# Small tables on another DMA queue, adapter tables ahead of the weights, weight splits moved off GpSimd, and the MLP's high half made by ScalarE

## The chip, the cores and the metric

One Trainium2 chip, one core. The metric is device time in microseconds (us) for one launch. Five engines run side by side: TensorE (PE, its weight loads are PEld), VectorE (DVE), ScalarE (ACT), GpSimd (POOL), and SyncE (SP), which here only issues DMAs. Each engine executes its own instructions in the order they are written, and semaphores tie them together.

## The reference

x holds 32 sequences of 128 tokens with 512 features. Four residual layers follow each other, all conditioned on one small number per sequence:

```python
# L0: masked attention pooling
attn_in = tanh(x @ W1 + b1); scores = attn_in @ v
mask = l <= j | l >= j | l != j, by prompt type
x = x + (softmax(where(mask, scores, -1e30)) @ x) / count(mask)
# L1: adapter of 8 profiles, all its tables picked by profile id
z = relu(x @ down_w[p] + down_b[p]); y = x + z @ up_w[p] + up_b[p]
x = x + (y - mean(y)) * rsqrt(var(y) + 1e-5) * ln_g[p] + ln_b[p]
# L2: Laplacian over features and over tokens, and a logistic term
x = x + zX * lap_x(x) + zY * lap_y(x) + zR * x * (1 - x)
# L3: MLP, 512 -> 2048 -> 384 shared + 128 of one of 8 experts
h = gelu(x @ W1 + b1)
x = x + concat(h @ W2 + b2, h @ We[e] + be[e])
```

Everything is fp32.

## The kernel before, in words

**Precision.** An fp32 product is made of three faster ones: every operand is split into a high half, which is the operand rounded to the type fp32r, and a low half, which is what the rounding left. The products are high x high, high x low, low x high. So each weight needs two operations before it can be used: a cast on ScalarE (high) and a subtraction on another engine (low).

**Steps and slots.** Two sequences form a pair; a pair's 256 tokens are processed together. Each engine's program is a sequence of calls step(p, front, mlp). A step with mlp=True runs the MLP of pair p in 16 slots t = 0 to 15, one for each 128 columns of the hidden layer, and between them, in fixed slots, pieces of the "front" (layers L0 to L2) of pair p+1. The dictionary STEADY says which piece stands in which slot. step(-1, True, False) is the opening: only the front of pair 0, in 26 slots by the dictionary OPENING. step(0, True, True) is the first step with an MLP ("step 0"). Then come 14 steps alike and the last, which has no front. The order of the work on each engine is therefore written out by hand: within a slot first the MLP's operations, then the front's pieces, then splits.

**The MLP's inner chain.** In slot t PE computes h[t] = x3T x w1[:, t] with 12 matmuls (mlp_in, L808) into one half of PSUM's h_ps; ScalarE applies Gelu in place (L500); VectorE casts that to h_hi (L687) and subtracts to h_lo (L689). In slot t+1, after its own mlp_in and front piece, PE runs mlp_out(t) (L825), which needs both halves. h_hi and h_lo have two buffers each, so the writer of slot t waits for mlp_out(t-2).

**The front's chain for a pair.** Hidden layer of L0 (L867, in later steps the split form L860), Tanh (L506), scores (L875), softmax (L694 to L510, Exp has a table of its own on ScalarE), pooling (L840 to L844), x1 (L719), transposition (L833), adapter down (L902), up, y (L727), statistics, reciprocal root on POOL (L464), norm (L738, L742), x2 (L748), Laplacian (L921, L923, L751, L756, L761, L765), transposition (L833) and its split x3T_hi (L570), x3T_lo (L780). POOL also adds the up bias (L456) and the norm bias (L461) once x1 is there, makes the neighbour sum (L467) and the part of the residual with the MLP's output bias (L447, L448). In the opening a wait of POOL for the up bias stands ahead of its reciprocal root.

**Loads.** SP issues every DMA, in program order. It begins with the halves of L0's weight and of xT (transposed x), then the small tables: cols (biases, v), pt (prompt types), idx (profiles and experts), then x. After idx has landed it reads indices (index) and issues loads whose source depends on them: the first adapter's tables (load_biases, load_down, load_up), weights 0 and 1 (load_weights(0): four DMAs, 1.2 MB), the second adapter's tables, weights 2 and 3, and so on. load_weights(g) brings w1, w2 and two experts' columns for slots 2g and 2g+1. In the opening groups 2 to 4 are issued at EARLY_LOAD, and groups 5 to 7 in step 0 at LATE_LOAD. The second adapter's biases and gain lie for the moment in the places of weights 13 to 15 (tables).

**Weight splits.** EARLY_AT and LATE_AT say in which slot of the opening and of step 0 which weight is split. ScalarE does both casts (split_weights_hi, L484 for w1 and L485 for the 128x640 slice w2e), VectorE the subtraction for w1 (split_w1_lo, L626), POOL that for w2e (split_w2_lo, L431). Later steps split only the experts' columns (L489 on ScalarE, L639 on VectorE).

Of the kernel before, what the change touches and what calls it, by code (L numbers as in the profile page):

```python
# [24 lines left out]
F32 = mybir.dt.float32  # L25
# [7 lines left out]
P = 128  # L33
# [29 lines left out]
EARLY_AT = {10: 0, 12: 1, 15: 2, 17: 3, 20: 4, 22: 5}  # L63
LATE_LOAD = {1: 5, 5: 6, 6: 7}
LATE_AT = {0: 6, 2: 7, 3: 8, 4: 9, 5: 10, 6: 11, 7: 12, 8: 13, 9: 14, 10: 15}
# [17 lines left out]
def build(nc, x, xT, pt, prof, zXYR, expert, l0_w1, cols_src, dw, db, uw, ub, lng, lnb,  # L83
          w1, w2, b2, we, be, out):
    with ExitStack() as ctx:
# [100 lines left out]
        def h_slot(t):  # L186
            return h_ps[t % 2][:, 0:TOK]
# [50 lines left out]
        def _(sp):  # L238
# [19 lines left out]
            def load_up_weights(e, j, k):  # L258
                sp.dma_start(adapter(k)[1], uw[bass.ds(e, 1)].rearrange("a p n -> p (a n)")).then_inc(uw_in[j], 16)
# [105 lines left out]
            sp.dma_start(cols[:, :], cols_src).then_inc(cols_in, 16)  # L365
            sp.dma_start(pt_i[:, :], pt.rearrange("a n -> (a n)").partition_broadcast(P)).then_inc(pt_in, 16)
            sp.dma_start(idx[:, 0, :], prof).then_inc(idx_in, 16)
            sp.dma_start(idx[:, 1, :], expert).then_inc(idx_in, 16)
# [10 lines left out]
            load_weights(0, es_first)  # L379
            load_down(e_second, 1, 1)  # L380
            load_up_weights(e_second, 1, 1)
            load_gain(e_first, 0, 0)
            load_biases(e_second, 1, 1)
            load_gain(e_second, 1, 1)
            load_weights(1, es_first)
# [13 lines left out]
        def _(pool):  # L399
# [29 lines left out]
            def split_w2_lo(w):  # L429
                pool.wait_ge(w2_hi_made, w + 1)  # L430
                pool.tensor_tensor(w2e_lo[:, w, :], w2e_raw[:, w, :], w2e_hi[:, w, :].bitcast(F32),  # L431
                                   ALU.subtract).then_inc(w2_lo_made, 1)

            def step(p, front, mlp):
                s = p + 1
                at = STEADY if mlp else OPENING
                first = isinstance(p, int) and p == 0
                for t in range(HC if mlp else OPENING_SLOTS):
# [29 lines left out]
                    if front and not mlp and t in EARLY_AT:  # L468
                        split_w2_lo(EARLY_AT[t])
                    if first and t in LATE_AT:  # L470
                        split_w2_lo(LATE_AT[t])

# [8 lines left out]
        def _(act):  # L481
# [9 lines left out]
            def step(p, front, mlp):  # L491
# [4 lines left out]
                for t in range(HC if mlp else OPENING_SLOTS):  # L496
                    if mlp:
                        n = HC * p + t
                        act.wait_ge(h_done, n + 1)
                        act.activation(h_slot(t), h_slot(t), ACT.Gelu, bias=b1_sb[:, t:t + 1]).then_inc(gelu_made, 1)  # L500
# [70 lines left out]

            act.wait_ge(masks_made, 5)
# [11 lines left out]
        def _(dve):  # L584
# [38 lines left out]
            def split_w1_lo(w):  # L623
                part = slice(w * P, (w + 1) * P)
                dve.wait_ge(w1_hi_made, w + 1)
                dve.tensor_tensor(w1_lo[:, :, part], w1_raw[:, :, part], w1_hi[:, :, part].bitcast(F32),  # L626
                                  ALU.subtract).then_inc(w1_lo_made, 1)

# [27 lines left out]
            def step(p, front, mlp):  # L656
# [4 lines left out]
                for t in range(HC if mlp else OPENING_SLOTS):  # L661
# [20 lines left out]
                    if mlp:  # L682
                        n = HC * p + t
                        dve.wait_ge(gelu_made, n + 1)
                        if not (first and t < 2):
                            dve.wait_ge(out_done, n - 1)
                        dve.tensor_copy(h_hi[:, t % 2, :], h_slot(t)).then_inc(h_hi_made, 1)  # L687
                        dve.wait_ge(h_hi_made, n + 1)
                        dve.tensor_tensor(h_lo[:, t % 2, :], h_slot(t), h_hi[:, t % 2, :].bitcast(F32),  # L689
                                          ALU.subtract).then_inc(h_lo_made, 1)  # L690
# [79 lines left out]
                    if front and not mlp and t in EARLY_AT:  # L770
                        split_w1_lo(EARLY_AT[t])
                    if first and t in LATE_AT:
                        split_w1_lo(LATE_AT[t])
# [223 lines left out]
```

## Time and profile before

| | |
|---|---|
| time, three runs | 928.87, 929.20, 929.42 us; median 929.2 us |
| profiled execution | span 928.2 us from first to last instruction; the profile gives no other time for it |
| PE busy | 887.6 us (96%) |
| DVE busy | 692.9 us (75%) |
| ACT busy | 406.3 us (44%) |
| POOL busy | 226.6 us (24%) |
| mean granted TensorE clock | 0.98 of full speed |

The busy times are of the whole span. In the profile's strip of 40 slices PE is busy in five tenths of the first slice, one tenth of the second, and eight or more of nearly all others. "Busy" for PE is a modelled figure: the ends of pipelined matmuls are computed. A row of the timeline gives start, duration, engine, line, operation, output and inputs, and in brackets how long the engine had been idle before it and what released it.

### The profile page before, as it was taken

How to read it: one execution, taken by the hardware profiler on the slowest of the kernel's cores; microseconds unless marked ns; L12 is line 12 of the kernel's file. 1: busy time of each engine (PE TensorE's matmuls, PEld its weight loads, DVE VectorE, ACT ScalarE, POOL GpSimd, SP SyncE). 2: the span in 40 equal slices, each digit the busy share in tenths (PEclk: the TensorE clock that was granted, in tenths of full speed). 3: DMA queues.
4: the chain of work that ended last, by engine and by line, in shares of the span. 5: the costliest groups of instructions: out<-in, count | busy, mean ns of one | idle time of the engine just before them, and what ended most of it. 6: DMA issues, size and time to landing. Idle time of an engine off the chain costs nothing.

```text
span 928.2 us, 18778 instructions
## 1 busy us (share of the span) xinstructions
PE 887.6 (96%) x5624; PEld 799.2 (86%) x5624; DVE 692.9 (75%) x1514; ACT 406.3 (44%) x824; POOL 226.6 (24%) x226
## 2 busy tenths in 40 slices
PE   5198899999999999999999999999999999999998
PEld 3087799999989999999999999999999999999987
DVE  5879868779586876958687696877769687776833
ACT  3455454434445443444544345354534535353321
POOL 2727222131312213131221303122120312212110
PEclk8679999999999999999999999999999999999999
DMA  7927425244352533524252343426335342623100
GB/s 221 316 69 207 129 81 161 89 114 146 85 158 75 157 96 105 156 85 157 69 164 93 100 156 92 147 73 167 94 93 161 96 140 80 158 96 93 59 19 23
DMA packets 139144, 110.92 MB, mean 120 GB/s; under 512 B 13556, under 2 KB 114548, under 8 KB 139124
## 3 DMA queue, kind: packets, MB, share of 16 engines
q1 hardware_dynamic: 139124, 110.69, 40.8%
q8 instruction: 8, 0.13, 0.1%
q14 instruction: 12, 0.10, 0.0%
HBM read 102.26 MB, written 8.39 MB: 119 GB/s over the span
## 4 chain that ended last, share of the span: by engine, by line
PE 89%; DVE 4%; issue 2%; SPq 2%; DMA 1%; POOL 1%; ACT 1%; DVEq 0%; POOLq 0%
PE h_ps L808 38%; PE acc L825 36%; PE small L902 3%; PE sc L860 2%; PE turn L833 2%; PE wide L842 1%; PE wide L840 1%; PE wide L844 1%; PE wide L923 1%; PE wide L921 1%; PE wide L833 1%; PE sc L875 1%; DMA w2e_raw<-in_we 1%; DVE w_lo L626 1%; DMA w2e_raw<-in_ub 1%
## 5 line engine op out<-in xcount | busy, mean ns | idle before, releaser
L500 ACT ACTIVATE h_ps<-h_ps,cols 128x256 f32<-128x256 f32 x256 | 114.7, 448 | 430.0 <-PE h_ps L808 429.8
L687 DVE CAST h_hi<-h_ps 128x256 fp32r<-128x256 f32 x256 | 108.6, 424 | 183.9 <-ACT h_ps L500 178.6
L825 PE MATMUL acc<-w2e_hi,h_hi 128*128 128x512 f32 x512 | 212.5, 415 | 0.1
L825 PE MATMUL acc<-w2e_lo,h_hi 128*128 128x512 f32 x512 | 201.3, 393 | 0.0
L825 PE MATMUL acc<-w2e_hi,h_lo 128*128 128x512 f32 x512 | 200.7, 392 | 0.0
L808 PEld LDWEIGHTS h_ps<-x3T_hi,w_hi 128*128 128x128 f32 x1024 | 156.7, 190 | 21.1 <-DVE w_lo L626 1.1
L808 PE MATMUL h_ps<-x3T_lo,w_hi 128*128 128x256 f32 x1024 | 165.3, 284 | 0.0
L808 PE MATMUL h_ps<-x3T_hi,w_lo 128*128 128x256 f32 x1024 | 165.1, 284 | 0.0
L808 PE MATMUL h_ps<-x3T_hi,w_hi 128*128 128x256 f32 x1024 | 164.3, 283 | 0.8 <-DVE w_lo L626 0.8
L808 PEld LDWEIGHTS h_ps<-x3T_lo,w_hi 128*128 128x128 f32 x1024 | 141.8, 192 | 0.0
L808 PEld LDWEIGHTS h_ps<-x3T_hi,w_lo 128*128 128x128 f32 x1024 | 141.6, 192 | 0.0
L825 PEld LDWEIGHTS acc<-w2e_hi,h_lo 128*128 128x128 f32 x512 | 96.3, 188 | 22.3
L689 DVE TENSOR_TENSOR h_lo<-h_ps,h_hi 128x256 fp32r<-128x256 f32 x256 | 108.7, 424 | 8.8
L825 PEld LDWEIGHTS acc<-w2e_hi,h_hi 128*128 128x128 f32 x512 | 96.7, 189 | 16.1 <-DVE h_lo L689 0.5
L825 PEld LDWEIGHTS acc<-w2e_lo,h_hi 128*128 128x128 f32 x512 | 96.9, 189 | 14.5
L456 POOL TENSOR_TENSOR ya<-xt,ub_sb 128x512 f32<-128x512 f32 x31 | 49.5, 1596 | 194.9 <-DVE xt L719 194.9
L447 POOL TENSOR_TENSOR res<-x,b_sb 128x384 f32<-128x384 f32 x32 | 38.8, 1211 | 234.4 <-DMA out_x<-res 234.4
L639 DVE TENSOR_TENSOR w2e_lo<-w2e_raw,w2e_hi 128x512 fp32r<-128x512 f32 x120 | 83.1, 692 | 2.1 <-ACT w2e_hi L489 1.9
L489 ACT CAST w2e_hi<-w2e_raw 128x512 fp32r<-128x512 f32 x120 | 73.5, 612 | 0.0
L467 POOL TENSOR_TENSOR ya<-xt 128x510 f32<-128x510 f32 x32 | 33.2, 1036 | 159.9 <-DVE xt L748 159.9
L631 DVE TENSOR_TENSOR scratch<-xt,scratch 128x512 fp32r<-128x512 f32 x64 | 46.9, 732 | 3.6 <-ACT scratch L518 3.6
L461 POOL TENSOR_TENSOR x<-xt,lnb_sb 128x512 f32<-128x512 f32 x31 | 40.8, 1316 | 0.0
(135 smaller groups left out, 1132.0 us busy)
## 6 DMA issues: line engine op xcount, KB each, us to landing
w2e_raw<-in_we SPq DMA_DIRECT2D x256, 128.0 KB, 2.4
xt<-in_x SPq DMA_DIRECT2D x16, 512.0 KB, 3.5
out_x<-res SPq DMA_DIRECT2D x32, 256.0 KB, 2.1
ub_sb<-in_ub SPq DMA_DIRECT2D x31, 256.0 KB, 4.0
lnb_sb<-in_lnb SPq DMA_DIRECT2D x31, 256.0 KB, 5.4
dw_sb<-in_dw SPq DMA_DIRECT2D x31, 256.0 KB, 3.4
uw_sb<-in_uw SPq DMA_DIRECT2D x31, 256.0 KB, 4.9
lng_sb<-in_lng SPq DMA_DIRECT2D x31, 256.0 KB, 3.9
```

The costliest lines, as they stand in the source:

```text
L447: pool.tensor_tensor(res[:, j, 0:SH], x3[:, j, 0:SH], b2_sb[:, :], ALU.add).then_inc(res_made, 1)
L456: pool.tensor_tensor(ya[:, j, :], xt[:, j, :], tables(k)[0], ALU.add).then_inc(xb_made, 1)
L461: pool.tensor_tensor(x3[:, j, :], xt[:, j, :], tables(k)[1], ALU.add).then_inc(xb_made, 1)
L467: pool.tensor_tensor(ya[:, j, 1:D - 1], xt[:, j, 0:D - 2], xt[:, j, 2:D], ALU.add).then_inc(nb_made, 1)
L489: act.copy(experts_of(w2e_hi, c), experts_of(w2e_raw, c)).then_inc(e_hi_made, 1)
L500: act.activation(h_slot(t), h_slot(t), ACT.Gelu, bias=b1_sb[:, t:t + 1]).then_inc(gelu_made, 1)
L631: dve.tensor_tensor(wide_lo[j], source, wide_hi[j].bitcast(F32), ALU.subtract).then_inc(wide_lo_made[j], 1)
L639: dve.tensor_tensor(experts_of(w2e_lo, c), experts_of(w2e_raw, c), experts_of(w2e_hi, c).bitcast(F32), ALU.subtract).then_inc(e_lo_made, 1)
L687: dve.tensor_copy(h_hi[:, t % 2, :], h_slot(t)).then_inc(h_hi_made, 1)
L689: dve.tensor_tensor(h_lo[:, t % 2, :], h_slot(t), h_hi[:, t % 2, :].bitcast(F32), ALU.subtract).then_inc(h_lo_made, 1)
L808: last = pe.matmul(h_slot(t), w[:, c, t * P:(t + 1) * P], v[:, c, :], start=(c == 0 and i == 0), stop=(c == DC - 1 and i == 2))
L825: last = pe.matmul(acc[j][:, :], v[:, t % 2, j * P:(j + 1) * P], w[:, t, cols], start=(t == 0 and i == 0), stop=(t == HC - 1 and i == 2))
```

## The change: what it does

1. The four small tables (cols, pt, and the two rows of idx) are issued on ScalarE's DMA queue, as the first instructions of ScalarE, instead of on SP's queue between xT and x.
2. SP issues the second adapter's down and up tables, both sequences' biases and gains before load_weights(0), which now stands right ahead of load_weights(1).
3. POOL no longer splits weights. VectorE does both subtractions of a weight in one function. In the opening only weights 0 to 2 are split (slots 14, 20, 22) instead of 0 to 5; in step 0 weight t+3 in slot t, for t = 0 to 12, instead of ten weights in slots 0 and 2 to 10. ScalarE's casts follow the same tables.
4. h_hi is made by ScalarE with a second Gelu from the same PSUM input, ahead of the Gelu in place, instead of VectorE's cast. ScalarE waits for its own first result before it overwrites the input.

```diff
-EARLY_AT = {10: 0, 12: 1, 15: 2, 17: 3, 20: 4, 22: 5}
+EARLY_AT = {14: 0, 20: 1, 22: 2}
 LATE_LOAD = {1: 5, 5: 6, 6: 7}
-LATE_AT = {0: 6, 2: 7, 3: 8, 4: 9, 5: 10, 6: 11, 7: 12, 8: 13, 9: 14, 10: 15}
+LATE_AT = {t: t + 3 for t in range(HC - 3)}
@@ SP
-            sp.dma_start(cols[:, :], cols_src).then_inc(cols_in, 16)
-            sp.dma_start(pt_i[:, :], pt.rearrange("a n -> (a n)").partition_broadcast(P)).then_inc(pt_in, 16)
-            sp.dma_start(idx[:, 0, :], prof).then_inc(idx_in, 16)
-            sp.dma_start(idx[:, 1, :], expert).then_inc(idx_in, 16)
             load_x(0)
...
             e_second = index(0, 1)
-            load_weights(0, es_first)
             load_down(e_second, 1, 1)
             load_up_weights(e_second, 1, 1)
+            load_biases(e_second, 1, 1)
             load_gain(e_first, 0, 0)
-            load_biases(e_second, 1, 1)
             load_gain(e_second, 1, 1)
+            load_weights(0, es_first)
             load_weights(1, es_first)
@@ POOL
-            def split_w2_lo(w):
-                pool.wait_ge(w2_hi_made, w + 1)
-                pool.tensor_tensor(w2e_lo[:, w, :], w2e_raw[:, w, :], w2e_hi[:, w, :].bitcast(F32),
-                                   ALU.subtract).then_inc(w2_lo_made, 1)
...
-                    if front and not mlp and t in EARLY_AT:
-                        split_w2_lo(EARLY_AT[t])
-                    if first and t in LATE_AT:
-                        split_w2_lo(LATE_AT[t])
@@ ScalarE
                         act.wait_ge(h_done, n + 1)
+                        if not (first and t < 2):
+                            act.wait_ge(out_done, n - 1)
+                        act.activation(h_hi[:, t % 2, :], h_slot(t), ACT.Gelu, bias=b1_sb[:, t:t + 1]).then_inc(h_hi_made, 1)
+                        act.wait_ge(h_hi_made, n + 1)
                         act.activation(h_slot(t), h_slot(t), ACT.Gelu, bias=b1_sb[:, t:t + 1]).then_inc(gelu_made, 1)
...
+            act.dma_start(cols[:, :], cols_src).then_inc(cols_in, 16)
+            act.dma_start(pt_i[:, :], pt.rearrange("a n -> (a n)").partition_broadcast(P)).then_inc(pt_in, 16)
+            act.dma_start(idx[:, 0, :], prof).then_inc(idx_in, 16)
+            act.dma_start(idx[:, 1, :], expert).then_inc(idx_in, 16)
             act.wait_ge(masks_made, 5)
@@ VectorE
-            def split_w1_lo(w):
+            def split_weights_lo(w):
                 part = slice(w * P, (w + 1) * P)
                 dve.wait_ge(w1_hi_made, w + 1)
                 dve.tensor_tensor(w1_lo[:, :, part], w1_raw[:, :, part], w1_hi[:, :, part].bitcast(F32),
                                   ALU.subtract).then_inc(w1_lo_made, 1)
+                dve.wait_ge(w2_hi_made, w + 1)
+                dve.tensor_tensor(w2e_lo[:, w, :], w2e_raw[:, w, :], w2e_hi[:, w, :].bitcast(F32),
+                                  ALU.subtract).then_inc(w2_lo_made, 1)
...
-                        dve.tensor_copy(h_hi[:, t % 2, :], h_slot(t)).then_inc(h_hi_made, 1)
-                        dve.wait_ge(h_hi_made, n + 1)
                         dve.tensor_tensor(h_lo[:, t % 2, :], h_slot(t), h_hi[:, t % 2, :].bitcast(F32),
                                           ALU.subtract).then_inc(h_lo_made, 1)
```

## Rows read from the trace of the kernel before

**Rows 1.** Stage windows of step 0: stretch, length, busy per engine, clock, DMA.

```profile
49.90:68.63 18.73, 18.71 (x99) 16.78 (x99) 12.02 (x26) 12.54 (x23) 5.76 (x4) 0.84 0.19 60
68.63:82.50 13.87, 12.19 (x78) 10.71 (x77) 13.04 (x20) 7.57 (x16) 12.38 (x10) 1.00 0.54 143
82.50:104.81 22.31, 17.53 (x104) 15.06 (x103) 21.36 (x40) 11.13 (x22) 12.53 (x10) 0.98 0.75 214
104.81:117.06 12.25, 12.25 (x71) 11.09 (x70) 9.74 (x17) 4.77 (x9) 0.09 (x1) 0.90 0.28 86
```

**Rows 2.** Stage windows of the same slots of a steady step (order PE, PEld, DVE, ACT, POOL).

```profile
171.47:186.87 15.40, 15.40 (x104) 14.19 (x102) 10.97 (x30) 8.44 (x17) 3.26 (x4) 1.00 0.25 77
186.87:198.60 11.73, 11.73 (x78) 10.63 (x77) 7.24 (x16) 4.84 (x11) 5.67 (x4) 1.00 0.48 134
198.60:214.72 16.12, 16.12 (x104) 14.63 (x103) 13.85 (x34) 6.76 (x15) 3.17 (x4) 1.00 0.58 160
214.72:225.89 11.17, 11.17 (x71) 10.01 (x70) 9.57 (x17) 4.51 (x9) 0.00 (x0) 1.00 0.31 98
```

**Rows 3.** The chain that ended last, in the opening: start, length, what.

```profile
17.06 5.59 DMA w2e_raw<-in_ub
```

**Rows 4.** Timeline of the opening, 4 to 26 us: issues and the adapter's norm.

```profile
4.12 0.23 SPq L368 DMA_DIRECT2D idx<-in_expert  x1
8.40 0.36 SPq L272 DMA_DIRECT2D ub_sb<-in_ub  x1
...
22.27 0.16 DVE L735 TENSOR_TENSOR vpe<-mv,vpe 128x1 f32<-128x1 f32 x1
...
25.35 0.54 POOL L464 TENSOR_TENSOR rstd<-vpe,half 128x1 f32<-128x1 f32 x1
25.93 0.55 DVE L738 TENSOR_SCALAR ya<-ya,mv,rstd 128x512 f32<-128x512 f32 x1 [2.17 <-POOL rstd L464]
```

**Rows 5.** Timeline of the opening, 28 to 50 us.

```profile
28.93 0.68 DVE L626 TENSOR_TENSOR w_lo<-w_raw,w_hi 128x512 fp32r<-128x512 f32 x1
...
31.56 1.34 DVE L738 TENSOR_SCALAR ya<-ya,mv,rstd 128x512 f32<-128x512 f32 x1
...
34.46 1.55 DVE L626 TENSOR_TENSOR w_lo<-w_raw,w_hi 128x512 fp32r<-128x512 f32 x1
...
35.42 9.78 POOL L431 TENSOR_TENSOR w2e_lo<-w2e_raw,w2e_hi 128x640 fp32r<-128x640 f32 x5
...
35.93 2.03 DVE L631 TENSOR_TENSOR scratch<-xt,scratch 128x512 fp32r<-128x512 f32 x1
...
46.45 0.74 DVE L761 SCALAR_TENSOR_TENSOR x<-ya,zxyr,x 128x512 f32<-128x512 f32 x1
...
49.92 1.19 PE L808 MATMUL h_ps<-x3T_hi,w_hi 128*128 128x256 f32 x4 [0.77 <-DVE w_lo L626]
```

**Rows 6.** Timeline of a steady step's slots 1 to 3, 174 to 182 us.

```profile
174.63 0.47 ACT L506 ACTIVATE th<-sc,cols 128x256 f32<-128x256 f32 x1 [1.07 <-PE sc L860]
...
176.46 1.28 ACT L510 ACT_TABLE_LOAD   x1
...
178.18 0.40 ACT L510 ACTIVATE prob<-prob,nmax 128x128 f32<-128x128 f32 x1 [0.44 <-DVE nmax L698]
...
181.31 0.42 DVE L689 TENSOR_TENSOR h_lo<-h_ps,h_hi 128x256 fp32r<-128x256 f32 x1
...
181.89 0.48 PE L825 MATMUL acc<-w2e_hi,h_hi 128*128 128x512 f32 x1
```

**Rows 7.** Timeline across the end of a steady step, 225 to 227 us.

```profile
225.63 0.68 DVE L780 TENSOR_TENSOR x3T_lo<-wide,x3T_hi 128x512 fp32r<-128x512 f32 x1
...
226.85 0.64 PE L808 MATMUL h_ps<-x3T_lo,w_hi 128*128 128x256 f32 x4
```

**Rows 8.** Groups by line and shape, step 0: count, busy, mean ns, idle before.

```profile
L431 POOL TENSOR_TENSOR w2e_lo<-w2e_raw,w2e_hi 128x640 fp32r<-128x640 f32 x10 | 16.8, 1690 | 18.5 <-ACT w2e_hi L485 18.5
...
L485 ACT CAST w2e_hi<-w2e_raw 128x640 fp32r<-128x640 f32 x10 | 7.3, 729 | 0.0
...
L484 ACT CAST w_hi<-w_raw 128x512 fp32r<-128x512 f32 x10 | 6.2, 618 | 2.2 <-DMA w2e_raw<-in_we 2.2
```

More of the change, by code:

```diff
@@ L436, in step @@
                 at = STEADY if mlp else OPENING
-                first = isinstance(p, int) and p == 0
                 for t in range(HC if mlp else OPENING_SLOTS):
@@ L770, in step @@
                     if front and not mlp and t in EARLY_AT:
-                        split_w1_lo(EARLY_AT[t])
+                        split_weights_lo(EARLY_AT[t])
                     if first and t in LATE_AT:
-                        split_w1_lo(LATE_AT[t])
+                        split_weights_lo(LATE_AT[t])
                     if mlp and experts_at(t, SPLIT_EXPERTS):
```

## The prediction

> **What bounds the kernel now.** I read first the stage windows, which give each engine's busy time in a stretch. A steady step (two sequences, 16 slots of the MLP) shows PE busy in all of its 54.42 us [rows 2]: nothing is left there but the risk of a new stall. The first step with an MLP, which I call step 0, takes 67.16 us, and PE is idle for 6.5 of them [rows 1]. Then the chain of waits of the opening: its longest piece is the landing of the second adapter's up bias, 17.06 to 22.65 [rows 3]. Last the timeline, for what runs side by side. From 35.4 to 45.2 POOL does five weight subtractions, about 1.96 us each, and VectorE's elementwise operations take 2.0 us each where the same forms take 0.68 to 0.74 once POOL is still [rows 5]. PE idles through all of that; the first MLP matmul starts at 49.92. So 50 us of opening plus 12.7 us of excess in step 0 are what this change can touch.
>
> **Opening, the index and the small tables.** SP issued the expert index at 4.12 as the last of four and the first load that depends on it at 8.40 [rows 4]. On ScalarE's queue, which is free then, the four are issued beside SP's first loads; SP saves four issues of 0.4 us, and the index comes 2.0 us sooner. On the computing path this gives little, since it runs through the second half of xT, which is not moved: about 0.25 us, from x landing sooner. Bounds 0 and 1.
>
> **Opening, adapter tables ahead of the weights.** Ahead of the up bias there are now two adapters' tables, 1.5 MB, instead of these and the 1.2 MB of weights 0 and 1. With the index 2 us sooner it lands at about 14, before POOL wants it (at 18.0, when x1 of the second sequence is ready). So POOL does its two table additions by 21 and the reciprocal root of sequence 0 as soon as the variance is there (22.43) instead of at 25.35 [rows 4]; VectorE's norm, 25.93 before, then waits only for the side split that ends at 23.5: -2.4 us. Late next is VectorE itself.
>
> **Opening, splits out of POOL and out of the chain.** I replay VectorE's order with undisturbed durations. The first sequence's norm starts at 23.5, the second's statistics end at 26.65. The split of weight 0 (28.93, 0.68) no longer stands ahead of x2: x2[0] ends at 27.4. The norm of sequence 1 still meets POOL's neighbour sum, as before (1.34 instead of 0.54): done 29.1, where it was 32.9. x2[1] is done at 30.55. The split of weight 1 (1.55) is gone from there. The six operations from 35.93 to 45.78 took 2.0 each; one may still meet POOL's second neighbour sum (+0.9), the others take 0.68 to 0.74: the first sequence's Laplace sum is done at 35.9 instead of just before 46.45, where the next operation starts. What was only delayed then comes in front of the second sequence's (46.45 before): one weight's two splits, 0.68 + 0.85. I take 0.85 for the 128x640 subtraction on VectorE from 0.68 for 128x512; the bounds are 0.68 and POOL's mean for it, 1.69 [rows 8]. The second Laplace sum ends at 38.8 (before: 46.45 and two operations of 0.75, 48.0), transposition and eviction follow as before, and the first MLP matmul starts at 40.7 instead of 49.92: -9.2. Splits 1 and 2 and the low half of x3T keep VectorE until 42.95, and PE wants that low half at 42.55: +0.4. The opening gives **-8.8 us**. Weights 0 to 2 have landed (the weights' queue is 2 us ahead of before and ScalarE needs them from 31 on). Bounds -6.5 (another two or three meetings with POOL) and -10.
>
> **The rule that speaks against it.** The rows show that VectorE and POOL exclude each other when both work in SBUF. The Trainium skill (SBUF — State Buffer, section "SBUF: two separate sides") says the shared port pair is an exclusive lock, taken by whichever starts first, and that a VectorE operation with two SBUF inputs falls under it whenever POOL reads SBUF. By that rule the moved subtraction stays under the lock, with POOL's additions as its partner; where every one met one, the result would be the first rival below.
>
> **Step 0.** I compare it with the steady step slot by slot [rows 1, 2]. Slots 0 to 4: 18.73 against 15.40; the 3.3 us are half clock and the unsplit L867 product, which stay. New is the split of weight 4 in slot 1, behind the two Exp and ahead of Gelu(2): two casts of 0.62 and 0.73 [rows 8], whose ends overlap a little. In the steady step h_lo(2) starts at 181.31, ends at 181.73, and PE uses it at 181.89 [rows 6], so nothing covers this: +1.1. Slots 5 to 7: 13.87 against 11.73. PE waited there for x1, whose chain was held by POOL's splits; VectorE's own work after the change is about 11.5 us, so I take 12.0: -1.9. Slots 8 to 12: 22.31 against 16.12, VectorE busy in 21.36. After: the steady 13.85, less five h_hi casts of 0.42, plus five weights at 0.68 + 0.85, is 19.4; with a meeting with POOL 19.8: -2.5. VectorE stays the bound here. Slots 13 to 15: 12.25 against 11.17, the excess being the half clock after PE's wait of 2.6 us at 102.6; with shorter waits it goes: -1.1. Sum **-4.4 us**, step 0 at 62.8. The wait of ScalarE for weights 12 and 13 (until 84.07) goes too, since they are cast two slots later; SP's order after that is bound to PE's progress and moves with it. Floor of step 0 by the same windows: 18.73 + 11.73 + 16.12 + 11.17 = 57.75; ceiling 67.2.
>
> **Second Gelu instead of a cast, 256 times.** It reads PSUM and writes SBUF; the nearest row is Tanh on the same shape, 0.47 [rows 6]; Gelu into PSUM takes 0.45. It replaces 0.42 on VectorE in the same place of the chain (Gelu, high, low), and there is no added hop; its wait on out_done is already past, for PE finishes that product before it starts this slot's first. Behind it in ScalarE's queue everything comes 0.47 later, 7.5 us a step, and ScalarE goes from 24.55 to 32 of 54.42 us. The cover is its idle time, 1.8 us per slot in the mean. Where it is thin: in slot 1, the table load (1.28) shifts from 176.46 to 176.93 and ends at 178.21, while Exp started at 178.18, having waited 0.44 for the maximum. So the 0.47 is hidden but for about 0.05, and h_lo(2), at 181.31, comes 0.05 to 0.1 later against a slack of 0.1 [rows 6]. At the end of the step the cast of xT comes 0.47 later, and x3T_lo, ready at 226.31, would be ready at 226.8; PE wants it at 226.85 [rows 7]. I charge 0.1 us per step, **+1.5 us** over 15 steps; bounds 0 and 3. The casts taken from VectorE gain nothing: PE is full. The last step's chain of three keeps its length.
>
> **Sum.** -8.8 - 4.4 + 1.5 = -11.7 on a span of 928.2: 916.5. The page gives no time of the profiled execution outside its span; the median of the runs is 929.2, 1.0 above, which I carry over: **917.5 us**.
>
> **Rivals.**
> (a) The lock moves with the splits. In step 0 VectorE has 26 weight subtractions and POOL its own twelve or so; if four or five more of these meet, at 0.9 to 1.3 us each (the excess of the disturbed rows [rows 5]), step 0 stays at 67.2. For it: slots 8 to 12 have no idle VectorE. Against: POOL's busy time falls from 30.75 us to some 14. 929.2 - 8.8 + 1.5 = **921.9**.
> (b) VectorE does not gate PE in step 0 and the steady steps lose nothing: step 0 at its floor, -9.4. For it: ScalarE and VectorE both keep a few slots' lead with the weights. Against: the sum of 19.4 in 16.12 us. 929.2 - 8.8 - 9.4 = **911.0**.
> (c) The new order of loads does not do what it says: the up bias still lands late, because the queue is filled by x and the first adapter. Then -2.4 falls away: **919.9**. Against: only 1.5 MB go ahead of it.
> (d) Slower than before: ScalarE becomes the gate of every steady step. Its place is Gelu(2): if neither the second Gelu of slot 1 nor that of slot 2 were covered, h_lo(2) would come 0.94 later, and PE would stand 0.94 in each of 15 steps, +14.1: 929.2 - 13.2 + 14.1 = **930.1**. It decides from 13.2 / 15 = 0.88 us per step. For it: a slack of only 0.1 at that place. Against: the wait of 0.44 ahead of Exp, and that Gelu, high, low keeps its length.
>
> **Chances.** Forecast 0.60, (a) 0.15, (b) 0.13, (c) 0.07, (d) 0.05. The range 911.5 to 922.5 holds the forecast with its bounds, (a), (c) and the edge of (b). A change within 0.2% (1.9 us) is about what this measurement cannot tell from none. Faster 0.94, the same 0.02, slower 0.04.
>
> **What would show it.** Right: POOL's two additions for sequence 1 end near 21; VectorE's operations between 30 and 36 take 0.7; the first MLP matmul is at 40 to 42; step 0 has a PE wait of about 1 us for h_lo(2) and VectorE over 90% busy in slots 8 to 12; steady steps are 54.4 to 54.6. Wrong: a first MLP matmul after 43, steady steps over 54.7, or step 0 under 60 or over 65.

## The result, and the profile after

The changed kernel takes **924.7 us** (median of 4 runs, 924.18 to 924.98) against 929.04 us (928.78 to 929.42) of the kernel before on the same chip: ratio 0.9949, 95% interval 0.9938 to 0.9961, so 4.3 us faster. The prediction said 917.5, with 911.5 to 922.5: the direction was right, the size and the range were not.

The spans of the two profiled executions are 928.2 and 922.6, 5.6 apart where 11.7 was forecast. They part into three, by the starts of the first MLP matmul and of step 1:

| part | before | after | difference | forecast |
|---|---|---|---|---|
| opening, to the first MLP matmul | 49.92 | 42.03 | -7.9 | -9.2 |
| step 0 | 67.14 | 67.08 | -0.1 | -4.0 |
| all behind it | 811.14 | 813.49 | +2.35 | +1.5 |

The prediction counted the +0.4 for x3T_lo with the opening; that wait falls behind the first MLP matmul, so here it stands in step 0.

Step 0 gained nothing. Stage windows of the kernel after, the slots of [rows 1] (stretch, length; busy time and instructions of PE, PEld, DVE, ACT, POOL; granted clock, DMA share, GB/s):

```profile
42.03:64.46 22.43, 19.60 (x98) 17.21 (x99) 15.00 (x31) 15.61 (x30) 2.92 (x3) 0.80 0.33 108
64.46:76.44 11.98, 11.94 (x79) 10.70 (x78) 11.28 (x16) 9.86 (x22) 6.41 (x4) 1.00 0.60 155
76.44:95.77 19.33, 16.64 (x104) 14.71 (x103) 18.83 (x39) 13.58 (x28) 3.98 (x5) 1.00 0.83 245
95.77:109.11 13.34, 11.67 (x71) 10.07 (x70) 11.32 (x18) 7.60 (x15) 0.55 (x1) 1.00 0.27 80
```

Slots 5 to 7 (13.87 before, 11.98 now) and slots 8 to 12 (22.31, now 19.33) gained about what was forecast. Slots 0 to 4 lost 3.7 (18.73, now 22.43), slots 13 to 15 lost 1.1 (12.25, now 13.34). PE is idle for 7.25 us of step 0, 6.5 before: the idle time only moved. The five longest waits stand in the timeline of the kernel after (start, length, engine, line, operation; in brackets the idle time before it and what ended it):

```profile
45.90 1.22 PE L803 MATMUL h_ps<-x3T_lo,w_hi 128*128 128x256 f32 x4 [1.82 <-DVE x3T_lo L775]
...
59.52 0.47 PE L820 MATMUL acc<-w2e_hi,h_hi 128*128 128x512 f32 x1 [1.01 <-DVE h_lo L684]
...
80.18 1.13 PE L897 MATMUL small<-xT_raw,dw_sb 128*128 128x128 f32 x8 [2.14 <-issue]
...
98.08 0.47 PE L820 MATMUL acc<-w2e_hi,h_hi 128*128 128x512 f32 x1 [0.72 <-DVE h_lo L684]
...
102.31 0.50 PE L918 MATMUL wide<-scratch,lap 128*128 128x512 f32 x1 [0.96 <-DVE scratch L628]
```

Four of the five are waits for VectorE. The third is for a transfer: PE waits for one semaphore that the next adapter's down table and its down bias (0.5 KB) share. SP issues them at 72.61 and 73.32, behind a group of weights. By the trace the table lands after 5.6 us (78.2), the bias after 6.8 (80.1), so it is the bias, which PE's product does not read, that ends this wait. The wait at 45.90 has its cause in the same timeline, engines DVE and POOL:

```profile
37.83 0.82 DVE L623 TENSOR_TENSOR w2e_lo<-w2e_raw,w2e_hi 128x640 fp32r<-128x640 f32 x1
...
40.18 1.37 POOL L437 TENSOR_TENSOR res<-x,b_sb 128x384 f32<-128x384 f32 x1 [6.66 <-DVE x L760]
40.61 1.62 DVE L623 TENSOR_TENSOR w2e_lo<-w2e_raw,w2e_hi 128x640 fp32r<-128x640 f32 x1
...
43.02 1.62 DVE L623 TENSOR_TENSOR w2e_lo<-w2e_raw,w2e_hi 128x640 fp32r<-128x640 f32 x1
...
45.17 0.68 DVE L775 TENSOR_TENSOR x3T_lo<-wide,x3T_hi 128x512 fp32r<-128x512 f32 x1
```

The subtraction of weight 0 takes 0.82, those of weights 1 and 2 take 1.62 each. POOL, now free of splits, starts its residual additions (L437, L438, from 40.18 to 45) as soon as x is final. In the kernel before it was held by splits and came to them in step 0 (timeline of the kernel before):

```profile
67.68 1.01 POOL L447 TENSOR_TENSOR res<-x,b_sb 128x384 f32<-128x384 f32 x1
```

x3T_lo is ready 1.8 us after PE could use it.

Slot 1 is 0.4 longer than before (4.00, was 3.59) without any wait of PE: the granted clock is 0.85 in it, where it was 0.95.

VectorE meets POOL again further on. Timeline of the kernel after, engines DVE and POOL:

```profile
65.05 1.66 POOL L446 TENSOR_TENSOR ya<-xt,ub_sb 128x512 f32<-128x512 f32 x1 [20.09 <-DVE xt L714]
65.48 1.92 DVE L623 TENSOR_TENSOR w2e_lo<-w2e_raw,w2e_hi 128x640 fp32r<-128x640 f32 x1
...
95.28 1.04 POOL L457 TENSOR_TENSOR ya<-xt 128x510 f32<-128x510 f32 x1 [6.00 <-DVE xt L743]
95.31 1.55 DVE L620 TENSOR_TENSOR w_lo<-w_raw,w_hi 128x512 fp32r<-128x512 f32 x1
...
97.53 0.41 DVE L684 TENSOR_TENSOR h_lo<-h_ps,h_hi 128x256 fp32r<-128x256 f32 x1
```

Undisturbed these splits take 0.82 and 0.68. Two more operations are stretched in the same way, at 73.97 (1.92) and 75.81 (1.78). The one at 95.31 ends 0.87 later for it, and h_lo behind it is what PE waits 0.72 for at 98.08.

The opening starts later than before. Chain of waits of the kernel after, its first long piece; then, from its timeline, issues on ScalarE's queue and PE's first matmul:

```profile
1.22 4.97 DMA xT_raw<-in_xT
```

```profile
0.72 0.43 ACTq L562 DMA_DIRECT2D cols<-in_cols  x1
...
2.24 0.25 ACTq L565 DMA_DIRECT2D idx<-in_expert  x1
...
6.23 3.78 PE L862 MATMUL sc<-xT_raw,l_w_raw 128*128 128x256 f32 x8 [6.23 <-DMA xT_raw<-in_xT]
```

The first half of xT lands 5.0 us after its issue at 1.22. In the kernel before it was 2.7 after 1.23, and the first matmul stood at 4.02:

```profile
4.02 3.87 PE L867 MATMUL sc<-xT_raw,l_w_raw 128*128 128x256 f32 x8 [4.02 <-DMA xT_raw<-in_xT]
```

The page's queue part shows how little the new queue carries:

```profile
q1 hardware_dynamic: 138832, 110.66, 41.4%
...
q10 hardware_dynamic: 292, 0.03, 0.0%
```

The steady step is 54.59 us against 54.41 to 54.43 before. No wait is listed there; the two thin places of the prediction show it. Timeline of the kernel after at the start of a steady step, and at its slot 3:

```profile
163.94 0.68 DVE L775 TENSOR_TENSOR x3T_lo<-wide,x3T_hi 128x512 fp32r<-128x512 f32 x1
...
164.18 0.64 PE L803 MATMUL h_ps<-x3T_hi,w_lo 128*128 128x256 f32 x4
...
164.68 0.74 PE L803 MATMUL h_ps<-x3T_lo,w_hi 128*128 128x256 f32 x4
...
173.79 0.42 DVE L684 TENSOR_TENSOR h_lo<-h_ps,h_hi 128x256 fp32r<-128x256 f32 x1 [3.25 <-ACT h_ps L490]
...
174.26 0.50 PE L820 MATMUL acc<-w2e_hi,h_hi 128*128 128x512 f32 x1
```

x3T_lo ends at 164.62 and its four matmuls start at 164.68 and take 0.74, where [rows 7] has 0.64 with the operand ready 0.54 ahead: 0.1 lost. At slot 3, h_lo(2) ends at 174.21, and PE takes it at 174.26: 0.05 lost. The page's groups give the second Gelu its price, 0.47 each:

```profile
L488 ACT ACTIVATE h_hi<-h_ps,cols 128x256 fp32r<-128x256 f32 x256 | 121.4, 474 | 341.7 <-PE h_ps L803 338.2
```

### The profile page after: what moved, and what is told of

The parts are those of the page before. It is cut to its first block, busy times and chain, and to the rows that moved or that the text cites. A ratio compares the mean times of both kernels' runs of the same rounds, so it can differ in the third digit from the quotient of the medians.

```text
span 922.6 us, 19032 instructions
## 1 busy us (share of the span) xinstructions
PE 889.0 (96%) x5624; PEld 800.1 (87%) x5624; DVE 588.7 (64%) x1274; ACT 523.4 (57%) x1080; POOL 195.7 (21%) x210
## 4 chain that ended last, share of the span: by engine, by line
PE 91%; DVE 5%; issue 1%; ACT 1%; DMA 1%; POOL 0%; SPq 0%; DVEq 0%; ACTq 0%
PE h_ps L803 38%; PE acc L820 37%; PE small L897 3%; PE turn L828 2%; PE sc L855 2%; PE wide L835 2%; PE wide L837 2%; PE wide L839 1%; DVE w2e_lo L623 1%; PE sc L862 1%; PE wide L918 1%; PE wide L916 1%; PE wide L828 1%; PE sc L870 1%; DMA xT_raw<-in_xT 1%
## 5 line engine op out<-in xcount | busy, mean ns | idle before, releaser
L488 ACT ACTIVATE h_hi<-h_ps,cols 128x256 fp32r<-128x256 f32 x256 | 121.4, 474 | 341.7 <-PE h_ps L803 338.2
L437 POOL TENSOR_TENSOR res<-x,b_sb 128x384 f32<-128x384 f32 x32 | 34.3, 1071 | 248.1 <-DMA out_x<-res 241.5
```

The source lines that it names most:

```text
L437: pool.tensor_tensor(res[:, j, 0:SH], x3[:, j, 0:SH], b2_sb[:, :], ALU.add).then_inc(res_made, 1)
L488: act.activation(h_hi[:, t % 2, :], h_slot(t), ACT.Gelu, bias=b1_sb[:, t:t + 1]).then_inc(h_hi_made, 1)
```

## The experiments

Below, "slot 8" is the ninth slot of step 0, "rest" is the span from the start of step 1. Each kernel was timed beside the kernel before on its own chip; medians of that were 929.66 (first four), 929.78, 929.84 and 929.98 (last four).

### The four parts alone

Small tables on ScalarE's queue, in the kernel before:

```diff
-            sp.dma_start(cols...); sp.dma_start(pt_i...); sp.dma_start(idx 0...); sp.dma_start(idx 1...)
+            act.dma_start(cols...); act.dma_start(pt_i...); act.dma_start(idx 0...); act.dma_start(idx 1...)
```

> The kernel before with one part of the change alone: the four small tables go through ScalarE's DMA queue. Theory Q (the second queue disturbs the first loads): the first half of xT lands at about 6.2 instead of 4.0, L0's first matmul moves with it, and as nothing else in the opening changes before the up bias lands (22.65), most of the 2.2 us is swallowed by that wait: the first MLP matmul at 49.9 to 50.5, time 0 to +0.7 us. Rival X (x, now issued 1.6 us sooner, takes the bandwidth): the same here; the run that holds x back tells them apart. Rival N (chance of one execution): xT lands at 4.0 as before.

Measured 929.77, ratio 1.0003 (0.9994 to 1.0012). The first matmul is at 6.56 (4.02), so the delay comes with this part, and yet the median stands still. The profiled execution (931.51) is the slowest of 11: its first MLP matmul is at 52.49, 2.6 later than before, where 49.9 to 50.5 was expected, its step 0 is 66.08, and the rest is as before. The end of this section comes back to such executions.

The second Gelu in place of VectorE's copy, in the kernel before:

```diff
+                        act.activation(h_hi[:, t % 2, :], h_slot(t), ACT.Gelu, ...).then_inc(h_hi_made, 1)
-                        dve.tensor_copy(h_hi[:, t % 2, :], h_slot(t)).then_inc(h_hi_made, 1)
```

> The kernel before with the second Gelu on ScalarE alone. Theory: every steady step gets 0.16 us longer (54.59 instead of 54.43), 0.11 of it in slot 0 where x3T_lo comes late and 0.04 in slot 3 where h_lo(2) comes late, +2.3 us over 15 steps; step 0 may win up to 1 us from VectorE's relief. Time +1.3 to +2.5 us. Rival: the lengthening comes from another part (the split schedule does not touch steady steps, so this would surprise): steady step 54.43, time 0 or below.

Measured 932.44, ratio 1.0027 (1.0016 to 1.0037): slower by 2.8. Rest 813.26 against 811.14, steady step 54.56; step 0 66.9, about as before. In the steady steps the second Gelu costs 2.1 of the expected 2.3 us, and next to nothing is won back in step 0, so the median came out a little above the expected range.

Adapter tables ahead of the weights, in the kernel before:

```diff
-            load_weights(0, es_first)
             load_down(e_second, 1, 1)
...
+            load_weights(0, es_first)
             load_weights(1, es_first)
```

> The kernel before with the adapter tables ahead of the weights alone. Theory: the up bias of the second adapter lands before POOL asks for it, POOL's reciprocal root of sequence 0 moves from 25.35 to about 22.5, and the chain behind it, still with POOL's splits, moves by the same: first MLP matmul at 47.5, time -2.4 us. Rival: weights 0 and 1, now later, hold the chain in place: below 1 us.

Measured 927.76, ratio 0.9982 (0.9973 to 0.9991): faster by 1.9, near the expected 2.4. The trace that was kept does not show it: the profiled execution took 929.52, 1.8 above the median, its first MLP matmul is at 50.63 (49.92 before, 47.5 expected), its step 0 is 65.93, the rest unchanged. It is another such execution. What it does show is the order: POOL is done with its two additions at 22.5 instead of 25.4.

The splits moved alone, in the kernel before:

```diff
-EARLY_AT = {10: 0, 12: 1, 15: 2, 17: 3, 20: 4, 22: 5}
+EARLY_AT = {14: 0, 20: 1, 22: 2}
-LATE_AT = {0: 6, 2: 7, 3: 8, 4: 9, 5: 10, 6: 11, 7: 12, 8: 13, 9: 14, 10: 15}
+LATE_AT = {t: t + 3 for t in range(HC - 3)}
-                    split_w2_lo(...)                      # POOL
+                dve.tensor_tensor(w2e_lo[:, w, :], w2e_raw[:, w, :], w2e_hi[:, w, :]..., ALU.subtract)
```

> The kernel before with the splits moved alone (both subtractions on VectorE, the new schedule), small tables and loads as before. Theory: the opening wins 6.5 us less the 1.8 us stall for x3T_lo, so x3T_lo's first matmul at about 47 instead of 51.8; step 0 behind it is 1.5 to 2 us shorter; time -6 us. Rival (the lock between VectorE and POOL moves with the splits): under -3 us.

Measured 927.12, ratio 0.9973 (0.9964 to 0.9982): faster by 2.5. The first MLP matmul comes at 43.58, 6.3 sooner, and step 0 grows to 71.07, 3.9 longer, with slot 0 at 7.93 (5.80 before), slot 3 at 4.21 (3.00) and slot 8 at 7.77 (5.02). Most of what the opening gains is handed back in step 0 by this part itself. 6 us were expected; the rival, with the lock moving along with the splits, had said under 3.

Alone the four give +0.1, +2.8, -1.9 and -2.5 (medians, against 929.66), together -1.5. All at once gave -4.3, and -4.4 when measured again: some of the parts gain only together, and which pair does it was not tried.

### The start of the opening

The changed kernel with the four small transfers on SP again (the first diff, read backwards):

> The changed kernel with the four small tables back on SP's queue, between xT and x. Theory Q and rival X both: xT's first half lands at 4.0 again, L0 ends 2.1 us sooner, nothing else holds the opening there, and the time falls by 1.5 to 2.2 us against the changed kernel, to about 922.8. Rival N (chance): no difference, or +0.3 for the later index.

Measured 924.53 (922.68 to 927.73), ratio 0.9954 (0.9938 to 0.9970). The first matmul is back at 4.07, the first MLP matmul at 40.38, where the prediction had 40.7; step 0 67.15. The medians differ by 0.2, on different chips, so it was measured again below.

The changed kernel with x held until xT has landed:

```diff
+            sp.wait_ge(hid_in[1], 32)
             load_x(0)
```

> The changed kernel, small tables still on ScalarE's queue, but SP holds x's load until both halves of xT have landed. Rival X: with x out of the way xT's first half lands at 4.0 and the start is repaired apart from x itself being late (x at 9 to 10, needed from 8). Theory Q: xT's first half still lands at about 6 since ScalarE's queue is what disturbs it, and the time gets worse, +1 to +4 us, as x and all loads behind it come later.

Measured 924.6, ratio 0.9950 (0.9938 to 0.9962). The first matmul is still at 5.84, and the expected loss of 1 to 4 us did not come. It is not x, issued sooner, that delays xT, but what stands on ScalarE's queue.

### Slot 0: order against lock

The changed kernel with x3T_lo ahead of the splits of weights 1 and 2 in VectorE's order:

```diff
-                    if front and not mlp and t in EARLY_AT:
-                        split_weights_lo(EARLY_AT[t])
+                    if front and not mlp and t == 14:
+                        split_weights_lo(0)
...
+                if front and not mlp:
+                    split_weights_lo(1); split_weights_lo(2)
```

> The changed kernel with VectorE's splits of weights 1 and 2 moved behind x3T_lo. Theory: PE's wait of 1.8 us for x3T_lo in slot 0 goes (x3T_lo is made by 43.3), the splits of weights 1 and 2 are then covered by the L0 product of slot 0, and time falls by 1.5 to 1.8 us against the changed kernel, to about 923. Rival: VectorE is the bound of step 0 anyway, the same work comes back as a wait in slots 1 to 3: within 0.4 us of the changed kernel.

Measured 922.4, ratio 0.992 (0.9903 to 0.9937). Slot 0 falls from 7.94 to 5.62 and slot 1 from 4.00 to 3.43, and slot 8 grows from 6.10 to 8.10: net in step 0 only -0.9, in the median -2.3 (the profiled execution, 923.59, lies 1.2 above it). In slot 8 the wait is 2.57 instead of 2.14, since PE comes sooner and the transfer does not, and the granted clock behind it is 0.57 instead of 1.00.

The changed kernel with POOL's residual held until x3T_lo is made, VectorE's order as it was:

```diff
+                            pool.wait_ge(x3T_lo_made, 2)
```

> The changed kernel with POOL's four residual additions of step 0 held until x3T_lo is made, all else as it is. Theory K (lock): without them the 128x640 subtractions of weights 1 and 2 take 0.82 instead of 1.62 and the wait for x3T_lo in slot 0 falls from 1.8 to 0.1 to 0.3 us, slot 0 from 7.9 to 6.4. Rival W (amount of work): the subtractions keep 1.6, the wait stays at 1.8.

Measured 923.56, ratio 0.9945 (0.9933 to 0.9958). Timeline of this kernel, first the three splits that took 1.62, 0.94 and 1.62 in the changed one:

```profile
39.68 0.82 DVE L624 TENSOR_TENSOR w2e_lo<-w2e_raw,w2e_hi 128x640 fp32r<-128x640 f32 x1
40.42 0.68 DVE L621 TENSOR_TENSOR w_lo<-w_raw,w_hi 128x512 fp32r<-128x512 f32 x1
41.02 0.82 DVE L624 TENSOR_TENSOR w2e_lo<-w2e_raw,w2e_hi 128x640 fp32r<-128x640 f32 x1
...
43.34 1.56 DVE L678 SCALAR_TENSOR_TENSOR prob<-before,cp,prob 128x128 f32<-128x128 bf16 x2
```

With POOL still, 0.82 each, and the wait for x3T_lo is gone (slot 0 5.67, slot 1 3.43). Of these 2.8 us slot 8 takes back 2.0, as in the run before (8.13, wait 2.58, granted clock 0.57), and step 0 is 66.31. So the wait of 1.8 is POOL's meeting with VectorE and not VectorE's order alone. The meeting does not vanish, it moves: with POOL's addition now at 43.21, the two products of L678, 0.60 a pair in the changed kernel, take 1.56. The Trainium skill (SBUF — State Buffer, section "SBUF: two separate sides") has the lock that does this; the traces agree, 0.82 against 1.62 for one and the same instruction.

### Slot 8: a transfer that covered a late engine

The changed kernel with weight groups 6 and 7 issued one slot later, so that the adapter's down table and bias go ahead of group 6:

```diff
-LATE_LOAD = {1: 5, 5: 6, 6: 7}
+LATE_LOAD = {1: 5, 6: 6, 7: 7}
```

> The changed kernel with weight groups 6 and 7 issued in slots 6 and 7 of step 0 instead of 5 and 6, so that the adapter's down and up tables go ahead of group 6. Theory L (PE's wait of 2.1 us ahead of the adapter's down product in slot 8 is for tables that queue behind 1.2 MB of weights): the wait goes, slot 8 falls from 6.1 to about 4.0 us, time -2 us. Rival V (VectorE is the bound of slots 8 to 12, the wait only covers its lateness): slot 8 shorter, slots 9 to 12 longer by as much, time within 0.5 us.

Measured 924.96, ratio 0.9948 (0.9935 to 0.9961): nothing gained. Slot 8 falls from 6.10 to 3.72, and slots 9 and 11 grow from 3.50 and 2.82 to 5.05 and 3.55; step 0 is 67.41. Timeline of this kernel:

```profile
84.33 0.50 PE L837 MATMUL wide<-scratch,side_hi 128*128 128x512 f32 x1 [1.29 <-DVE scratch L628]
```

Down table and bias land 2.7 and 3.3 us after their issue (5.6 and 6.8 before this edit), and the wait ahead of the down product is gone. But the wait of 2.14 at 80.18 was not the bound. While PE stood, VectorE went on (18.83 busy of 19.33 in these slots); without that wait PE meets VectorE's lateness one slot later.

### Slot 3 and the end of step 0

The changed kernel with no split in slot 1; from weight 4 on each weight is split one slot later:

```diff
-LATE_AT = {t: t + 3 for t in range(HC - 3)}
+LATE_AT = {0: 3, **{t: t + 2 for t in range(2, HC - 2)}}
```

> The changed kernel with no weight split in slot 1 of step 0, where Exp and its table loads stand; weights 4 to 15 are split in slots 2 to 13. Theory: slot 3 falls from 4.16 to 3.0 us, time -1.1 us. Rival: ScalarE and VectorE are late by as much in later slots (13 and 14 above all, which get weight 15's split): no gain.

Measured 923.43, ratio 0.9941 (0.9928 to 0.9954). Slot 3 falls from 4.16 to 3.04: the 1.1 that the prediction put on h_lo(2) is there and is this split. Slot 12 grows by 1.0 to 5.06, and step 0 is 65.96, 1.1 shorter.

### The second Gelu

The changed kernel, second Gelu in step 0 only, the copy on VectorE behind it:

```diff
+                        if first:
                             act.activation(h_hi[:, t % 2, :], h_slot(t), ACT.Gelu, ...)
...
+                        if not first:
+                            dve.tensor_copy(h_hi[:, t % 2, :], h_slot(t)).then_inc(h_hi_made, 1)
```

> The changed kernel with the second Gelu in step 0 only; from step 1 on VectorE casts h_hi as before. Theory: steady steps return to 54.43, time -2.3 us against the changed kernel, to about 922.4, step 0 unchanged. Rival: the steady step stays at 54.59, then its lengthening is not the Gelu's.

Measured 922.59, ratio 0.9924 (0.9911 to 0.9937). The rest is 811.27 instead of 813.49. The Gelu costs 2.2 us in the steady steps and nothing is bought with it there.

### All five edits, and the first one once more

The last version takes the five edits together: tables on SP, x3T_lo first, no split in slot 1, the later group, the second Gelu in step 0 only.

> The changed kernel with five edits: small tables back on SP's queue, x3T_lo ahead of the splits of weights 1 and 2, no split in slot 1, weight groups 6 and 7 one slot later, second Gelu in step 0 only. If the parts add up (-1.8, -2.8, -1.1, -2.1, -2.3, and the 2 us that slot 8 took back), first MLP matmul at 40.4, step 0 in 61 us, steady steps 54.42, span 913, time 915 us. Rival: another wait comes up in slots 12 to 14 and keeps it at 918.

Measured **917.62** (916.77 to 919.32), ratio 0.9877 (0.9863 to 0.9892): faster than both kernels though above the expected 915, 7.1 below the changed one by the medians (6.7 by the two ratios). First MLP matmul 40.31, step 0 63.41, rest 811.18. Alone the five gave -0.2, -2.3, -1.3, +0.3 and -2.1, -5.6 in sum: with VectorE relieved, the later group may no longer cost; that was not taken apart further. Waits of PE in this kernel from 40 to 104 us (engine, line, waited for: sum, times, longest):

```profile
PE h_ps L810 <- DVE w_lo L621: 1.7, 2, 1.0
PE wide L844 <- DVE scratch L629: 0.9, 1, 0.9
PE h_ps L810 <- ACT x3T_hi L565: 0.8, 1, 0.8
```

No wait over 1.0 is left in step 0, and VectorE still owns most of them.

Four kernels on one chip then asked whether the late start costs anything. The changed kernel again:

> The changed kernel itself, unchanged, as the yardstick for the three others of this call. 924.0 to 925.5. Theory Q (ScalarE's four small table transfers are served beside SyncE's loads of the first sequence and make those land 2 us later): first L0 matmul near 6. Rival S (the late landing in one profiled execution is scatter of the chip): it starts anywhere between 4 and 6 when profiled again.

Measured 925.6 (924.32 to 929.11), ratio 0.9961 (0.9946 to 0.9976); xT lands after 4.9, first MLP matmul at 42.30, span 923.4. Beside it the tables on SP:

> The changed kernel with cols, pt and the two rows of indices issued by SyncE again, measured this time beside the changed kernel on one chip. Theory Q: first L0 matmul at 4.1, and 1.5 to 2 us under the changed kernel of the same call (so about 922.8). Rival S, or a rival by which the two us are given back later: within 0.4 us of the changed kernel.

Measured 925.61 (923.74 to 927.43), ratio 0.9956 (0.9943 to 0.9969); xT after 2.9, first MLP matmul at 39.97, span 922.2. The five edits with the tables left on ScalarE's queue:

> The version with five edits, with one of them undone: cols, pt and indices on ScalarE's queue as in the changed kernel. Theory Q: first L0 matmul near 6, first MLP matmul near 42, 919.0 to 919.8 against 917.6 of the version with five edits. Rival S: 917.6 within 0.4.

Measured 917.97 (917.36 to 920.61), ratio 0.9869 (0.9854 to 0.9883); first matmul 6.22, first MLP matmul 44.70 in a profiled execution that was the slowest of four (920.61). And the changed kernel with only the two index rows on ScalarE's queue (cols and pt on SP):

> The changed kernel with cols and pt (128 partitions each) on SyncE's queue again and only the two rows of indices on ScalarE's. If it is the many small descriptors of cols and pt, served beside the first sequence's, that delay it: first L0 matmul near 4.3 and 1.5 us under the changed kernel. If any use of the second queue at the start does it: still near 6, and no time is gained.

Measured 925.68, ratio 0.9949 (0.9935 to 0.9964); xT lands after 3.6, first matmul 4.86. From 4.9 by way of 3.6 to 2.9, the two transfers to 128 partitions make 1.3 of the delay and the rows of indices 0.7.

The delay of 2 us is in every trace with all four small tables on that queue. In the medians it costs 0.0 here, 0.2 in the runs on different chips, 0.35 between the two versions with five edits. The expected 1.5 to 2 us did not come, though the delay did. Part of the reason is in slot 8: from the profile of the changed kernel to that with its tables on SP the first MLP matmul is 2.33 sooner and step 1 only 1.30, for slot 8 takes 7.62 instead of 6.54. Also, runs of one kernel lie up to 5 us apart, and the traces of two kernels show one thing that can part them. The opening of the kernel with only the indices moved, and then that of the changed kernel with its tables on SP:

```profile
20.32 0.76 PE L835 MATMUL wide<-scratch,side_hi 128*128 128x512 f32 x1 [0.78 <-issue]
20.89 0.63 PE L837 MATMUL wide<-scratch,side_hi 128*128 128x512 f32 x1
21.31 0.63 PE L839 MATMUL wide<-scratch,side_lo 128*128 128x512 f32 x1
```

```profile
19.31 0.48 PE L835 MATMUL wide<-scratch,side_hi 128*128 128x512 f32 x1 [0.78 <-issue]
19.62 0.39 PE L837 MATMUL wide<-scratch,side_hi 128*128 128x512 f32 x1
19.85 0.40 PE L839 MATMUL wide<-scratch,side_lo 128*128 128x512 f32 x1
```

The last two starts are 0.42 apart in the one, 0.23 in the other: 512 columns at 1.2 GHz, and near the level of 2.4 GHz. The granted clock of the profile reads 1.00 in both stretches, so here only the spacing tells the level. The first trace stays at the lower level to 28 us (in the second the adapter's next products, at 23.3, are already at the upper), and its first MLP matmul is at 43.34 for a first matmul only 0.7 later than the second's. The profiles of before and after both have the upper level by this point, so the table at the head of this section compares like with like.

The mean granted clock that the record has for every run sorts the rest. In the four profiles whose mean is 0.998 or 1.00 (the small tables and the adapter order, each alone in the kernel before, the five edits with the tables on ScalarE's queue, and the indices alone) the next three such matmuls, at 26 to 29 us, still start 0.42 apart; in all twelve whose mean is 0.982 to 0.987 both groups start 0.23 apart. Among runs with means of 0.982 to 0.991 only, the changed kernel has medians of 924.7 and 925.2 (four runs each), with its tables on SP 923.7 (four) and 924.0 (three), with only the indices moved 923.9 (three). Like against like, then, the small tables cost 1.0 and 1.2 us, near the 1.6 and 1.3 that the traces have at step 1; with the five edits it is 917.4 against 917.4 (three each), nothing. The groups are small and were formed afterwards. The equal medians come from unequal shares: 5 of 12 runs with the tables on SP lie over 926.5 (means of 0.976 or 0.998), 2 of 10 with them on ScalarE's queue. Whether the earlier start makes such runs more frequent, or chance does, stays open.

## Why the prediction was wrong, step by step

**Index and small tables, -0.25: wrong in sign in the trace.** That their transfers run beside SP's first loads was counted as free. They delay xT by 2.2 us, and the opening starts 2.2 later: in the profile this is the 1.3 by which the opening fell short. In the medians of all runs it is 0 to 0.35, among runs alike in granted clock 1.0 to 1.2.

**Adapter tables ahead, -2.4: right.** VectorE's norm of sequence 0 starts at 25.50, with the start 2.2 late; before 25.93 [rows 4]. Without the delay, with the tables on SP, it starts at 23.85 and 23.44, against the 23.5 of the working. Rival (c) fell.

**Splits out of the chain, with the two terms above -9.2 in all: right.** The operations from 34 to 37 take 0.68 to 0.75, where [rows 5] has 2.03; one, at 32.51, met POOL's neighbour sum and took 1.55, as the working had it; with the tables on SP the first MLP matmul is at 40.38 and 39.97 for the 40.7 that was worked out. The +0.4 for x3T_lo behind it was mis-sized: it measured 1.8. The working counted VectorE's splits at undisturbed durations and did not ask what POOL, set free, would do at once. The run that held POOL shows it.

**Step 0, -4.4: this step failed; it measured -0.1.** Its middle held in size: slots 5 to 7 at 11.98 for 12.0, slots 8 to 12 at 19.33 for 19.8. That is in part luck: three of VectorE's operations in slots 5 to 7 met POOL (1.92, 1.92, 1.78), which the working does not name, and PE's wait of 2.14 for a transfer in slot 8 is not in it. The +1.1 in slot 3 was exact and was taken away by the run without that split. What failed is slots 0 and 1 and slots 13 to 15: the forecast took VectorE's splits at undisturbed length there and PE as waiting for none but the 0.4. Slot 0 is 2.1 over before (the wait of 1.8, for which 0.4 was counted) and slot 1 0.4 over, at a lower granted clock; both excesses were gone when POOL was held, though slot 8 then took 2.0 us back. Slots 13 to 15 were forecast at 11.2 and measured 13.34. The working there took only the half clock away and left out that VectorE reaches slot 12 late with the last splits behind it; PE waits 0.72 and 0.96 for it, the first of them behind a split that met POOL. That cause is read from the trace; no run took it away, the run without a split in slot 1 only moved it to slot 12. VectorE's busy time in step 0 is about what it was, 56.43 against 56.16 [rows 1]: subtractions came in for the copies and the lock time that went. There was room for most of the 4.4: with five edits step 0 is 63.41, with VectorE still busy in 55.93 of it. The failure lies in where VectorE's work stood and what it met, which windows of busy time do not tell.

**Steady steps, +1.5: the mechanism right, the term too small.** It measured +2.35 over the same steps; two places were named, the second, whose slack of 0.54 was to be just spent, cost 0.1 a step, the other 0.05. The run without the Gelu there gave back 2.2.

**The 1.0 outside the span** was no such thing: in every run shown with both, time is span plus 1.8. The profile before stood for an execution of some 930.0, a little above the median; the one after, at 924.42, lies 0.3 below its own. Of the miss of 7.2 in the medians, 6.1 is in the spans (1.3 opening, 3.9 step 0, 0.85 steady) and 1.1 is this.

**Rivals.** (a), where step 0 stays at 67.2, is the nearest, and step 0 is 67.08. Its mechanism is there, its place was not: the meetings with POOL did not fill slots 8 to 12 but came ahead of slot 0, in slots 5 to 7, and one at 95.31. With the rest of the forecast it gives 921.9, so that it too fell short. (b) and (d) fell: PE waits for VectorE in four places, and the steady step lost 0.17, not 0.88. (The range, from 911.5, did not hold the 911.0 of (b).) Step 0 over 65 was one of the prediction's own signs of being wrong.

## What to carry to other kernels

When work is taken off an engine, ask what that engine does with its freedom: here POOL's own additions moved forward to the one place where VectorE was late, and doubled its subtractions. A wait that the profile names is not yet a bound; here VectorE, next in line, was busy in 18.83 of the 19.33 us around it, and removing the wait only uncovered VectorE. Look also at what the semaphore counts: this wait ended with a bias that PE does not read. And an operation that looks free because its engine idles (0.47 on ScalarE) has to be checked against every slack at the end of its queue: two places of 0.1 and 0.05 cost 2.2 us over 15 steps.

## What the hardware showed that was not expected

- **Small transfers on a second queue delayed large ones.** With 292 packets on ScalarE's queue the first half of xT, issued by SP in the same microseconds, landed 4.6 to 5.4 us after its issue in ten traces, where it took 2.7 to 3.3 in the seven with these tables on SP; with the two index rows alone, 3.6. The Trainium skill (DMA: Bandwidth & Descriptors, section "Issuing engines are not separate DMA queues") says that issuing on several engines saves only sequencer time and that all transfers interleave on the same 16 DMA engines. The delay fits that. Here it came to 2.2 us at the first matmul, where four issues of 0.4 us were saved on SP.
- **Equal waits, unequal clock.** Stage windows behind slot 8's wait, first of the changed kernel's second profile (wait 2.58), then of that with the tables on SP (wait 2.52):

```profile
81.08:85.00 3.92, 3.92 (x27) 3.65 (x28) 3.89 (x8) 2.89 (x6) 0.13 (x1) 1.00 0.89 250
```

```profile
78.23:82.20 3.97, 3.96 (x17) 3.42 (x18) 3.94 (x8) 2.89 (x6) 0.20 (x1) 0.63 0.77 219
```

  The granted clock is 1.00 in the one and 0.63 in the other, 27 matmuls against 17. The same wait in the kernels with x3T_lo first (2.57) and with POOL held (2.58) was followed by 0.57, and slot 8 took 8.10 and 8.13 instead of 6.54: 1.6 us more; the 2.14 of the changed kernel's first profile by 1.00. So in this slot the length of the wait alone does not tell whether the clock falls, and a comparison of two profiles here can owe 1.1 to 1.6 us to it.
